# Identity and causal mask in one transfer behind the rows of tile 0, with fewer idle products and another order of the first products

## The edit

Identity and mask become the two halves of one tensor of 128 rows of 512 bytes, loaded in one transfer that SyncE issues right after the rows of tile 0. The mask's own transfer and the waits for it go away. The idle products in front of the transposes of tile 0 go from 75 to 32, others from 18 to 8 and from 8 to 4. The products of tile 0 with slice 1 of Wv move from before the transposes of tile 1 to behind the products of tile 1 with slice 0.

```diff
-    mask_h = nc.dram_tensor("mask", [128, 128], BF16, kind="ExternalInput").ap()
-    ident_h = nc.dram_tensor("ident", [128, 128], BF16, kind="ExternalInput").ap()
+    idm_h = nc.dram_tensor("idm", [128, 256], BF16, kind="ExternalInput").ap()
...
+    idm = at("idm_sb", [128, 256], BF16)
+    ident, mask = idm[:, 0:128], idm[:, 128:256]
...
         def sync_program(sy):
-            sy.dma_start(ident[:], ident_h).then_inc(sem["d_ident"], 16)
             for t in range(NT):
...
                 sy.dma_start(xbuf[t % NX][:], x_h[t * 128:(t + 1) * 128, :]).then_inc(
                     sem[f"d_x{t % NX}"], 16)
+                if t == 0:
+                    sy.dma_start(idm[:], idm_h).then_inc(sem["d_ident"], 16)
 
             sy.wait_ge(sem["d_wk3"], 16)
-            sy.dma_start(mask[:], mask_h).then_inc(sem["d_mask"], 16)
...
             te.wait_ge(sem["d_ident"], 16)
-            idle_turns(75)
+            idle_turns(32)
             transposes(0)
             idle_turns(16)
             first_values(0, 0, (0,))
-            idle_turns(18)
-            first_values(0, 1, (0,))
+            idle_turns(8)
             transposes(1)
             idle_turns(15)
             first_values(0, 0, (1,))
-            first_values(0, 1, (1,))
-            idle_turns(8)
+            first_values(0, 1, (0, 1))
+            idle_turns(4)
             transposes(2)
...
-            te.wait_ge(sem["d_mask"], 16)
             te.wait_ge(sem["d_wqt"], 16)
```

More of the change, by code:

```diff
@@ L38 @@
 SEMS = (
-    "d_ident", "d_wqt", "d_mask", "d_wsb", "d_bb",
+    "d_ident", "d_wqt", "d_wsb", "d_bb",
     "d_wv0", "d_wv1", "d_wv2", "d_wv3", "d_wv4", "d_wv5", "d_wv6", "d_wv7", "d_wq0", "d_wq1", "d_wq2", "d_wq3",
@@ L80, in at @@
         return h
-    ident = at("ident_sb", [128, 128], BF16)
-    mask = at("mask_sb", [128, 128], BF16)
+    idm = at("idm_sb", [128, 256], BF16)
+    ident, mask = idm[:, 0:128], idm[:, 128:256]
     st1 = [at(f"st1_{i}", [128, 32], F32) for i in range(4)]
@@ L358, in transposes @@
                     ins = te.transpose(psT(t % 2)[:, c * 128:(c + 1) * 128],
-                                       xnbuf[t % 3][:, c * 128:(c + 1) * 128], ident[:])
+                                       xnbuf[t % 3][:, c * 128:(c + 1) * 128], ident)
                 ins.then_inc(sem["s_trx"], 1)
@@ L395, in idle_turns @@
                 for _ in range(n):
-                    te.matmul(psQ(NQB - 1)[:, 0:128], ident[:], ident[:], start=True, stop=True)
+                    te.matmul(psQ(NQB - 1)[:, 0:128], ident, ident, start=True, stop=True)
             def first_values(sl, q, tiles):
@@ L488, in scores @@
                     if hi == ti + 1:
-                        ins = te.matmul(psS[k][:, nb - 128:nb], ident[:], mask[:],
+                        ins = te.matmul(psS[k][:, nb - 128:nb], ident, mask,
                                         start=False, stop=True)
@@ L542, in transpose_q @@
                     ins = te.transpose(psTQ[j - NTP][:, c * 128:(c + 1) * 128],
-                                       xq[j % 2][:, c * 128:(c + 1) * 128], ident[:])
+                                       xq[j % 2][:, c * 128:(c + 1) * 128], ident)
                 ins.then_inc(sem["s_trq"], 1)
-            te.wait_ge(sem["d_mask"], 16)
             te.wait_ge(sem["d_wqt"], 16)
@@ L931 @@
     mask = np.where(r[:, None] >= r[None, :], 0.0, NEG_MASK).astype(ml_dtypes.bfloat16)
-    ident = np.eye(128).astype(ml_dtypes.bfloat16)
+    idm = np.ascontiguousarray(np.concatenate(
+        [np.eye(128).astype(ml_dtypes.bfloat16), mask], axis=1))
     nc = _get_nc()
     in_maps = [dict(x=x[b], wqT=wqT, wkT=wkT, wv=wv, wqt=wqt,
-                    wsb=wsb, bb=bb, mask=mask, ident=ident) for b in range(8)]
+                    wsb=wsb, bb=bb, idm=idm) for b in range(8)]
     res = run_bass_kernel_spmd(nc, in_maps, core_ids=list(range(8)))
```

## The computation

```python
def _L0_attn_ref(x, Wk, Wq, Wv):
    K, Q, V = x @ Wk, x @ Wq, x @ Wv
    scores = jnp.einsum('bnd,bmd->bnm', Q, K) / jnp.sqrt(jnp.float32(d))
    scores = jnp.where(causal[None, :, :], scores, -jnp.inf)
    return _softmax(scores) @ V
...
x = L0_attn_x                                  # (8, 2048, 1024) float32
x = x + _L0_attn_ref(_layernorm(x), Wk, Wq, Wv)
x = x + _L0_ffn_ref(_layernorm(x), weight_q, weight_scale, bias)  # rows quantised to int8
```

## The kernel as it stood

| | |
|---|---|
| Median of 3 runs | 344.02 us (343.48 to 344.1) |
| Profiled execution, time | 343.87 us |
| Profiled execution, span of the slowest core | 342.2 us (all cores 340.5 to 342.2) |
| TensorE matmul busy | 331.3 us, 97% |
| VectorE / ScalarE / GpSimd busy | 199.8 / 115.8 / 84.1 us |
| Chain that ended last | TensorE 89%, DMA 4%, ScalarE 3% |

### Its profile

The page is one execution under the profiler, slowest core; times in us unless marked ns, Lnnn a source line. Parts: engine busy times, 40 slices in busy tenths (PEclk is TensorE's granted clock), DMA queues, the critical chain, the costliest instruction groups (busy, mean ns, idle before and its releaser), DMA issues.

```text
span 342.2 us, 5620 instructions; the slowest of 8 cores (340.5 to 342.2 us)
## 1 busy us (share of the span) xinstructions
PE 331.3 (97%) x1788; PEld 163.1 (48%) x1788; DVE 199.8 (58%) x372; ACT 115.8 (34%) x216; POOL 84.1 (25%) x54
## 2 busy tenths in 40 slices
PE   5799999999999999999999999999999999999995
PEld 5654555554444444444454544444444454444443
DVE  1535767730533333331345478777887878878875
ACT  1355443331000000221265233435434435435570
POOL 5003300001000000000022055252553534543563
PEclk9999999999999999999999999999999999999999
DMA  5998999952500000061043157676766554795416
GB/s 124 237 189 245 255 244 215 177 170 74 174 0 1 2 0 2 0 134 56 2 117 102 32 115 139 153 108 162 181 175 152 155 150 109 181 190 131 84 69 240
DMA packets 45020, 43.16 MB, mean 126 GB/s; under 512 B 34112, under 2 KB 34368, under 8 KB 44992
## 3 DMA queue, kind: packets, MB, share of 16 engines
q1 hardware_dynamic: 40624, 34.41, 39.4%
q0 software_dynamic: 4368, 8.39, 13.9%
HBM read 31.52 MB, written 8.39 MB: 117 GB/s over the span
## 4 chain that ended last, share of the span: by engine, by line
PE 89%; DMA 4%; ACT 3%; issue 2%; DVE 1%; POOL 0%; DVEq 0%; ACTq 0%; POOLq 0%
PE psF L374 25%; PE psF L484 17%; PE psF L500 16%; PE psBF L520 13%; PE psBF L467 8%; PE psF L408 4%; DMA wv_sb<-wv 4%; PE psF L388 3%; PE psBF L358 2%; ACT xqf L832 1%; ACT xnT L795 1%; PE psF L533 1%; ACT xq L836 0%; ACT xn L867 0%; ACT A_sb L867 0%
## 5 line engine op out<-in xcount | busy, mean ns | idle before, releaser
L320 POOL TENSOR_TENSOR x1b<-x,bb_sb 128x1024 f32<-128x1024 f32 x15 | 35.3, 2353 | 164.3 <-DVE x L656 164.3
L484 PE MATMUL psF<-xnT,QT 128*128 128x512 bf16 (+3 forms) x320 | 61.4, 347 | 0.0
L500 PE MATMUL psF<-Vt,AT_sb 128*128 128x512 bf16 x272 | 61.3, 379 | 0.0
L846 ACT ACTIVATE A_sb<-psF,st 128x1024 bf16<-128x1024 f32 (+7 forms) x24 | 20.6, 860 | 84.4 <-DVE st L625 79.0
L520 PE MATMUL psBF<-wqt_sb,xqT 128*128 128x512 bf16 x208 | 47.3, 379 | 0.3 <-DVE xqT L760 0.3
L484 PEld LDWEIGHTS psF<-xnT,QT 128*128 128x128 bf16 x320 | 30.2, 98 | 30.5
L374 PE MATMUL psF<-wv_sb,xnT 128*128 128x512 bf16 x192 | 43.4, 379 | 0.6 <-ACT xnT L795 0.6
L500 PEld LDWEIGHTS psF<-Vt,AT_sb 128*128 128x128 bf16 x272 | 25.9, 98 | 29.7 <-issue 0.4
L656 DVE SCALAR_TENSOR_TENSOR x<-psF,st,xr 128x512 f32<-128x512 f32 x32 | 23.3, 747 | 16.5 <-PE psF L500 16.4
L327 POOL TENSOR_TENSOR outf<-t,x1b 128x1024 f32<-128x1024 f32 x12 | 28.2, 2354 | 16.9 <-DVE t L686 16.9
L621 DVE TENSOR_REDUCE st<-psF 128x1 f32<-128x1024 f32 (+7 forms) x24 | 21.4, 911 | 18.4 <-PE psF L484 12.5
(11 more groups left out here) (75 smaller groups left out, 317.7 us busy)
## 6 DMA issues: line engine op xcount, KB each, us to landing
xbuf<-x SPq DMA_DIRECT2D x16, 512.0 KB, 9.7
xr<-x SPq DMA_DIRECT2D x16, 512.0 KB, 4.9
y<-outf SPq DMA_DIRECT2D x14, 512.0 KB, 3.5
wv_sb<-wv POOLq DMA_DIRECT2D x8, 256.0 KB, 17.0
wqT_sb<-wqT POOLq DMA_DIRECT2D x4, 512.0 KB, 25.4
wkT_sb<-wkT POOLq DMA_DIRECT2D x4, 512.0 KB, 28.3
wqt_sb<-wqt POOLq DMA_DIRECT2D x1, 2048.0 KB, 11.1
wsb_sb<-wsb SPq DMA_DIRECT2D x1, 512.0 KB, 4.2
```

What stands on the lines that cost most here:

```text
L320: g.tensor_add(x1b_of(h)[:], x1[h % 2][:], bb[:]).then_inc(sem["s_x1b"], 1)
L484: ins = te.matmul(psS[k][:, b:b + n], QT[:, kc * S + ti * 128: kc * S + (ti + 1) * 128], xnT[:, c0:c0 + n], start=(kc == 0), stop=(kc == K ...
L500: ins = te.matmul(psMM[:, sl * 512:(sl + 1) * 512], AT_sb[h % 2][:, jj, :], Vt[:, jj * D + sl * 512: jj * D + (sl + 1) * 512], start=(jj = ...
L846: s.activation(A_sb[i % 2][:, lo * 128:hi * 128], psS[k][:, 0:(hi - lo) * 128], AF.Exp, scale=1.0 / 32.0, bias=stt[:, 2:3], accum_out=stt[ ...
```

## A guess before measuring

From about 19 us TensorE has almost no idle time (97% of the span), so only the first 19 us count. Terms of 0.2 + 0.2 = 0.4 us faster gave 343.6 us, range 342.6 to 344.9 us.

## Timing with the edit

The kernel needs nearly the same time, 0.44% more.

The kernel became slower: 345.52 us, median of 16 runs, against 343.97 us, median of 16 runs of the kernel before beside it. The ratio is 1.0044 with a 95% interval of 1.003 to 1.0058, about 1.5 us.

A forecast was written before the change was run, and what follows sets the result against it.

The forecast's parts named there:

- tile 0's rows come 0.40 us earlier: Start of the kernel: tile 0's rows are issued one slot, 0.40 us, earlier, with the transfers behind them sharing the bandwidth.
- Tile 2's term: Transfers at the start: tile 2's rows were expected to land perhaps 0.2 us earlier, worth 0.2 us of the sum.
- the transposes of tile 1 to be freed by the new order: TensorE stands still until the second value slice lands at 14.75 us; tile 1's transposes, queued behind it, move in front.
- four fewer in front of tile 2 were a gain: Tile 2's transposes wait only for normalised rows (18.54 us), not for idle products ending at 18.75 us; about 0.2 us.
- the 32 in front of tile 0: Idle products before tile 0's transposes: start about 7 us, last about 3.2 us, end near 10.2 us, cost nothing.
- The strongest way to the other side: TensorE begins 3.5 us later, value products of tiles 0 to 2 run slow: 1.5 us more, 345.1 us; slower: 0.21.
- The gain of 0.4 us: Expected total saving in the first 19 us, carried to the end one to one: 0.2 + 0.2 us.
- Its two terms: 0.2 us from tile 2's transposes waiting for normalised rows alone, and 0.2 us from tile 2's rows landing earlier.
- The wait for the second slice of Wv: TensorE's standstill before tile 1's transposes until the second value slice lands at 14.75 us; the new order puts them ahead.

## Review

### Why the prediction was wrong

The forecast was 343.6 us, 0.4 us faster; the measured change was about 1.5 us slower (345.52 against 343.97 us, ratio 1.0044, interval 1.003 to 1.0058).

**The main cause is TensorE's clock.** With the change, TensorE stands idle for 1.0 to 3.0 us between the transposes of tile 0 and those of tile 1 (0.35 to 1.5 us before; the median of eight cores went from 0.7 to 2.1 us). On three of eight cores of the profiled execution the granted clock then fell from 1.00 to 0.50, that is from 2.4 to 1.2 GHz, and on the core hit hardest it was back at 1.00 only by 22 us. That core took 6.15 us from tile 1's transposes to the products behind tile 2's, and a core at full clock 4.02 us; their spans were 343.4 and 341.4 us. TensorE is busy for 96% of the span, so little makes up for it, and the slowest of eight cores sets the time. Over 15 runs, 62 of 120 cores had lost clock, and one of these was the slowest in 13 of the 15. Those 62 had a mean span of 342.7 us, the 58 others 341.4 us, no longer than in the kernel before (341.5 us); a large cost of the transfers or of the order by itself should show on those 58 too. The proof is in one edit: 22 more idle products in the gap, which can only delay TensorE's own work, brought the kernel back to 1.0006 of the time before (0.9994 to 1.0018). The reverse holds too: the kernel before, with nothing changed but 34 idle products left out in the same stretch, lost clock on 65 of 96 cores and took 1.0018 of its time (1.0005 to 1.0032).

The Trainium skill, page "TensorE: Matmul & The Clock Gate", section "HAM oscillation — how this bites in real kernels", describes idle gaps while TensorE waits for a DMA, after which it runs at the lower of two clocks. The trace agrees for the core hit hardest: 0.50 behind 2.97 us of idle time, which waited for tile 1's normalised rows and so for the transfer of those rows.

**Where the gap comes from: a step that was mis-sized.** The prediction took from the new order of the transfers that tile 0's rows come 0.40 us earlier, by the issue slot that they gained, and tile 2's perhaps 0.2 us. Measured over eight cores, tile 0 came 1.8 us earlier (6.74 to 4.92 us), tile 1 0.2 us and tile 2 0.3 us. Tile 2's term was about right. But tile 0's work now ends early and tile 1's starts hardly earlier, and what lies between is idle time; what held tile 1's rows back wasn't tried. The same change takes 10 idle products and two value products out of just that place. Neither half makes the full loss: with the new transfers and the 32 products in front of tile 0 alone the kernel took 1.0022 of the time before (1.0004 to 1.0039), with the new order and the fewer idle products behind tile 0 alone 1.001 (0.9999 to 1.002); the idle time was 1.2 and 1.4 us in the median there, against 2.1 us with both.

**The step that failed.** The prediction took the transposes of tile 1 to be freed by the new order, and of the idle products it judged only whether they hold TensorE up: four fewer in front of tile 2 were a gain, and the 32 in front of tile 0 "end near 10.2 us, roughly when tile 0's normalised rows come; that costs nothing". How long TensorE would stand idle in front of tile 1, with 18 idle products cut to 8 there and tile 0 done sooner, was no term of the sum; it was put at nothing without a reason. It measured 2.1 us in the median, and the clock that fell behind it cost more than all that was gained. What idle products also do, keep the clock up until tile 1 is there, was counted nowhere. The times in that step were off as well: on the slowest core the 32 products took 3.6 us, but began at 4.84 us, not at about 7 us, and ended at 8.4 us.

**The strongest way to the other side was nearly right.** It named products at the slow rate during the value products of tiles 0 to 2, with 1.5 us and 345.1 us, and gave slower a chance of 0.21. That the size nearly fits is luck, since the way there was another: TensorE had reached the fast rate before tile 1 in spite of its later start, and lost it again in the gap. The slow rate was read off the rows ahead of the prediction (100 ns and 56 ns for one product), but no row was used to ask how long TensorE would stand idle after the change.

**The gain of 0.4 us may be there where the clock holds.** With 30 instead of 8 idle products in the gap of the kernel after, the cores that kept their clock had a mean span of 341.2 us, against 341.5 us for those of the kernel before beside it; the medians of the slowest such core in each run were 342.0 and 342.3 us. That is 0.3 us, but it compares chosen cores: those with a long gap tend to lose clock and drop out. Its two terms weren't shown apart: with the new order and the fewer idle products behind tile 0 alone, tile 2's transposes started 0.16 us earlier in the mean, yet no gain was measured in the time, and the cores that kept their clock had a mean span of 341.9 us. The wait for the second slice of Wv, which the forecast set out to remove, was read on the slowest core alone: it was 1.16 us there and 0 to 0.60 us on the seven others.

**What stays open.** The number of cores that lose clock doesn't give the loss in time. Without any idle products in front of tile 1's transposes, the kernel after had the clock fall on more cores (44 of 72), yet took no more time (1.0025, interval 1.0009 to 1.004). With the 34 idle products left out of the kernel before, 65 of 96 cores lost clock and the time rose by 0.2% only; the mean spans with and without the loss were 342.1 and 341.7 us there. With the new transfers and the 32 products alone, the kernel lost 0.2% with the clock down on 15 of 88 cores only; a wait of 1.17 us for a slice of Wv on its slowest profiled core may be the rest, which was not tried. Nor were the waits for the transposed softmax rows at about 318 us: 1.66 to 2.00 us on cores 0, 2 and 6 of the kernel after, and 0.53 us at most in the kernel before. And of the 1.5 us only about 1.1 us lie in the spans: the median span of the slowest core went from 342.4 to 343.5 us.

### What to carry to other kernels

An idle product that keeps TensorE's clock up is sized by the wait behind it, not by the data in front: when an input comes sooner and the next one doesn't, the fillers between them have to grow. Before idle products are cut, list for each wait how long TensorE will stand idle on the latest of the cores, since one core at half clock sets the time of all. And look at the granted clock of every core, not of the slowest alone: here cores of one execution, with and without the loss, showed cause and price side by side.

### What the runs showed that was not expected

Tile 0's rows gained far more than the issue slot of the 32 KB transfer that had been ahead of them: the slot was 0.40 us, the gain 1.8 us. It belongs to the new transfers, since with them and the 32 products alone tile 0's statistics started at 5.05 us in the mean, and with the new order alone at 6.91 us. The rows of throughput, 0 to 8 us in 40 slices, of core 1 of the kernel before:

```profile
GB/s 0 0 0 0 0 0 0 0 0 0 58 83 6 0 160 20 0 0 0 0 0 0 184 348 471 307 307 287 348 184 236 133 123 195 246 205 133 276 205 256
```

of core 4 of the kernel before:

```profile
GB/s 0 0 0 0 0 0 0 0 0 0 67 98 102 164 164 205 369 369 225 225 143 0 0 82 266 215 164 225 205 184 113 338 225 256 205 225 297 164 225 256
```

and of core 4 after:

```profile
GB/s 0 0 0 0 0 0 0 0 0 0 205 123 205 225 369 369 430 430 246 90 272 223 92 82 0 61 225 174 287 184 174 72 20 41 102 215 205 195 225 277
```

With the identity first, core 1 moves little until 4.4 us, and cores 2, 5 and 7 look much like it. But cores 0, 3, 4 and 6 move 307 to 389 GB/s between 3.2 and 3.6 us, and their tile 0 still started at 6.1 to 6.7 us, against 4.5 to 5.4 us on the eight cores after. So the standstill is only a part of it; what made it, and what the rest is, wasn't tried.

The length of the gap alone doesn't decide. In the same execution of the kernel after, core 1 lost its clock (0.50 from 16 to 18 us) after 1.67 us of idle time, and core 7 stood idle for 2.57 us and kept it, as its timeline shows (the transposes take 0.61 us):

```profile
14.26 0.61 PE L358 MATMUL psBF<-idm_sb,xnbuf 128*128 128x128 bf16 x8 [2.57 <-DVE xnbuf L592]
```

The granted clock of the first stretch can't be relied on either. It reads 1.00 while idle products take about 100 ns each, in both kernels; on core 4 of the kernel after, 15 such products at a granted 0.50 took 1.60 us from the first to the next instruction, 107 ns each. In the first stretch, the time of one product says more than the column.
